# Attention: unscaled probabilities, with the inverse of the sums multiplied into the context

## The edit

The probabilities are transposed as the exponentials leave them. TensorE spreads one over the sums into rows (feature by token) with products of the broadcast column and the identity, in `work_bank`; ScalarE copies these rows to SBUF; and VectorE multiplies the context by them as it copies it from PSUM, which ScalarE did before without the multiplication.

```diff
+        inv_rows = sb("inv_rows", [P, S])
...
-                        pe.wait_ge(probs_ready, head(b, n, a, 1, 1))
+                        pe.wait_ge(exp_done, head(b, n, a, 3, 3))
...
+            def turn_inverse(b, n, free):
+
+                claim_work(free)
+                pe.wait_ge(inv_done, head(b, n, 1, 1, 1))
+                for c in range(CH):
+                    for a in range(2):
+                        mm = pe.matmul(work_bank[AD * a:AD * a + AD, c * P:(c + 1) * P],
+                                       inv_sums[n % 2][:, a, c:c + 1].broadcast_to([P, AD]), ident[:, :],
+                                       start=True, stop=True)
+                mm.then_inc(inv_turned, 1)
...
                 if before:
+                    turn_inverse(b, n - 1, pair(b, n + 1, 3, 2) if ahead else pair(b, n + this, 3, 0))
                     mix(b, n - 1)
                 if this:
                     turn(b, n, 0, (0, 1))
                 if ahead:
+                    if before:
+                        pe.wait_ge(inv_out, pair(b, n, 1, 0))
                     project_v(nxt, pair(b, n + 1, 3, 2))
...
             def exps(b, n, a):
                 if not (n == 0 and first_batch(b)):
                     act.wait_ge(turned, head(b, n, a, 3, -3))
+                    act.wait_ge(inv_done, head(b, n, a, 1, -1))
...
-                    act.wait_ge(mixed, pair(b, n, 1, 0))
-                    act.activation(ctx_t[:, :], ctx_bank[:, :], ACT.Copy).then_inc(ctx_out, 1)
+                    act.wait_ge(inv_turned, pair(b, n, 1, 0))
+                    act.activation(inv_rows[:, :], work_bank[:, :], ACT.Copy).then_inc(inv_out, 1)
...
-            def normalise(b, n, a):
+            def invert(b, n, a):
                 dve.wait_ge(exp_done, head(b, n, a, 3, 3))
-                dve.reciprocal(inv_sums[a][:, :], sums[a][:, :]).then_inc(inv_done, 1)
-                dve.wait_ge(inv_done, head(b, n, a, 1, 1))
-                for i in range(CH):
-                    cols = slice(P_AT[i], P_AT[i] + (i + 1) * P)
-                    last = dve.tensor_scalar(probs[a][:, cols], probs[a][:, cols], inv_sums[a][:, i:i + 1], None,
-                                             ALU.mult)
-                last.then_inc(probs_ready, 1)
+                dve.reciprocal(inv_sums[n % 2][:, a, :], sums[a][:, :]).then_inc(inv_done, 1)
+
+            def normalise(b, n):
+                dve.wait_ge(inv_out, pair(b, n, 1, 1))
+                dve.wait_ge(mixed, pair(b, n, 1, 1))
+                dve.tensor_tensor(out=ctx_t[:, :], in0=ctx_bank[:, :], in1=inv_rows[:, :], op=ALU.mult)\
+                    .then_inc(ctx_out, 1)
...
                 if this:
-                    normalise(b, n, 0)
+                    invert(b, n, 0)
                 if ahead:
                     cos_parts(job)
                 if this:
                     maxima(b, n, 1)
+                if before:
+                    normalise(b, n - 1)
                 if this:
                     turn_out(b, n, 0)
                 if ahead:
                     rotate((n + 1) % 2, job)
                 if this:
-                    normalise(b, n, 1)
+                    invert(b, n, 1)
```

More of the change, by code:

```diff
@@ L1041, in attention @@
         sums = [sb(f"sums{a}", [P, CH]) for a in range(2)]
-        inv_sums = [sb(f"inv_sums{a}", [P, CH]) for a in range(2)]
+        inv_sums = [sb(f"inv_sums{p}", [P, 2, CH]) for p in range(2)]
+        inv_rows = sb("inv_rows", [P, S])
         probs = [sb(f"probs{a}", [P, P_COLS]) for a in range(2)]
@@ L1064, in attention @@
         scores_ready, max_done, exp_done = sem("scores_ready"), sem("max_done"), sem("exp_done")
-        inv_done, probs_ready = sem("inv_done"), sem("probs_ready")
+        inv_done, inv_turned, inv_out = sem("inv_done"), sem("inv_turned"), sem("inv_out")
         turned, turn_out_dve, turn_out_act = sem("turned"), sem("turn_out_dve"), sem("turn_out_act")
@@ L1398, in _ @@
             dve.memset(eps[:, :], LN_EPS_BLOCK).then_inc(consts, 1)
-            dve.memset(inv_sums[0][:, :], 0.0).then_inc(summed, 1)
+            dve.memset(inv_sums[0][:, :, :], 0.0).then_inc(summed, 1)
             for half, part in enumerate(halves):
```

## The program it belongs to

```python
q = apply_rotary_emb(q, cos, sin)
k = apply_rotary_emb(k, cos, sin)
scores = jnp.einsum('bhid,bhjd->bhij', q, k) * scale
scores = jnp.where(causal, scores, -jnp.inf)
probs = jax.nn.softmax(scores, axis=-1)
out = jnp.einsum('bhij,bhjd->bhid', probs, v)
out = out.transpose(0, 2, 1, 3).reshape(batch, seq_len, NUM_HEADS * HEAD_DIM)
out = jnp.einsum('btd,od->bto', out, wo)
```

## Where the time went without the edit

| | before |
|---|---|
| median of 3 runs | 4082.1 us (4076.43 to 4084.17) |
| profiled execution, time | 4085.14 us |
| profiled execution, span | 4083.3 us |
| PE matmul, busy in the span | 3817.2 us (93%) |
| DVE (VectorE), busy | 2975.2 us (73%) |
| ACT (ScalarE), busy | 2653.3 us (65%) |
| POOL (GpSimd), busy | 483.6 us (12%) |
| mean granted TensorE clock | 0.964 |

### One profiled run, no edit

One profiled execution on the slowest core, in us unless ns is written; L12 is line 12 of the kernel. 1 busy time (PEld: TensorE's weight loads), 2 busy tenths in 40 slices (PEclk: granted clock), 3 DMA queues, 4 the chain that ended last, 5 costly groups with the idle time before them and its releaser, 6 DMA issues. The chain is left out here.

```text
span 4083.3 us, 75557 instructions
## 1 busy us (share of the span) xinstructions
PE 3817.2 (93%) x20775; PEld 1742.6 (43%) x20775; DVE 2975.2 (73%) x4752; ACT 2653.3 (65%) x5756; POOL 483.6 (12%) x1050
## 2 busy tenths in 40 slices
PE   4999999999999994999999997899999999999996
PEld 2333333333333332666666664333333333333332
DVE  4777777777777765888888887677777777777775
ACT  2677777777777772555555554477777777777774
POOL 0000000110100001211212211000000010010001
PEclk6899999999999997999999998699999999999998
DMA  4333333333333332111111111333333333333332
GB/s 95 64 67 65 62 67 62 65 66 65 65 63 62 66 67 80 38 43 43 45 42 44 44 42 46 64 62 66 65 63 66 63 66 65 65 65 64 62 66 54
DMA packets 209136, 247.74 MB, mean 61 GB/s; under 512 B 33610, under 2 KB 116062, under 8 KB 208990
## 3 DMA queue, kind: packets, MB, share of 16 engines
q1 hardware_dynamic: 208990, 246.07, 29.5%
HBM read 49.98 MB, written 8.27 MB: 14 GB/s over the span
## 5 line engine op out<-in xcount | busy, mean ns | idle before, releaser
L734 DVE TENSOR_REDUCE ffn_neg_max<-ffn_score 128x2 f32<-128x1024 f32 (+1 forms) x1920 | 1847.6, 1007 | 716.3 <-PE ffn_score L551 713.7
L639 ACT ACTIVATE ffn_probs<-ffn_shifted 128x512 f32<-128x512 f32 x3072 | 1668.8, 597 | 501.0 <-PE ffn_shifted L567 481.0
L567 PE MATMUL ffn_shifted<-ffn_queries,ffn_keys 50*128 50x512 f32 x3072 | 1290.8, 473 | 60.1 <-ACT ffn_probs L639 52.7
L551 PE MATMUL ffn_score<-ffn_keys,ffn_queries 48*128 48x512 f32 x3072 | 1142.2, 452 | 2.0 <-DVE ffn_neg_max L734 1.9
L551 PEld LDWEIGHTS ffn_score<-ffn_keys,ffn_queries 48*128 48x128 f32 x3072 | 498.5, 188 | 772.6 <-issue 383.3
L581 PE MATMUL ffn_mix<-ffn_probs,ffn_values 128*32 128x512 f32 x6144 | 822.6, 608 | 0.0
L567 PEld LDWEIGHTS ffn_shifted<-ffn_queries,ffn_keys 50*128 50x128 f32 x3072 | 511.7, 186 | 351.3 <-ACT ffn_probs L639 313.5
L1350 ACT ACTIVATE a_probs<-a_score,a_neg_max 128x128 f32<-128x128 f32 (+3 forms) x512 | 264.5, 526 | 232.9 <-DVE a_neg_max L1453 232.9
L848 POOL TENSOR_TENSOR ffn_neg_parts<-ffn_neg_max,ffn_zero 128x8 fp32r<-128x8 f32 x384 | 76.8, 200 | 2611.9 <-DVE ffn_neg_max L734 2611.9
L1231 PE MATMUL a_score<-a_k_rot,a_q_rot 128*128 128x128 f32 (+3 forms) x1024 | 347.2, 455 | 7.1 <-DVE a_k_rot L1446 6.5
L1453 DVE TENSOR_REDUCE a_neg_max<-a_score 128x1 f32<-128x128 f32 (+3 forms) x512 | 220.5, 482 | 66.6 <-PE a_score L1233 66.4
(11 more groups left out here) (141 smaller groups left out, 3671.5 us busy)
## 6 DMA issues: line engine op xcount, KB each, us to landing
ffn_keys<-ffn_k_parts SPq DMA_DIRECT2D x576, 128.0 KB, 3.8
ffn_queries<-ffn_q_parts SPq DMA_DIRECT2D x576, 128.0 KB, 3.8
a_q_swap<-a_q_raw SPq DMA_DIRECT2D x256, 64.0 KB, 2.0
a_k_swap<-a_k_raw SPq DMA_DIRECT2D x256, 64.0 KB, 2.0
ffn_w_qk<-folded_weights SPq DMA_DIRECT2D x96, 129.0 KB, 3.4
ffn_w_node<-folded_weights SPq DMA_DIRECT2D x96, 128.5 KB, 3.2
ffn_w_v<-folded_weights SPq DMA_DIRECT2D x96, 64.0 KB, 2.8
ffn_queries<-ffn_neg_rows SPq DMA_DIRECT2D x384, 8.0 KB
```

Of the source, the lines that this page charges most:

```text
L551: mm = pe.matmul(score_bank[i], q[rows, j % 4, i * P:(i + 1) * P].bitcast(F32R), k[rows, j % 4, :].bitcast(F32R), start=True, stop=True)
L567: pe.matmul(shifted_bank[i % 2][:, :], k[rows, h % 4, i * P:(i + 1) * P].bitcast(F32R), q[rows, h % 4, :].bitcast(F32R), start=True, stop= ...
L639: act.activation(probs[g][:, h % 4, i, :], shifted_bank[i % 2][:, :], ACT.Exp).then_inc(exp_done, 1)
L734: dve.tensor_reduce(neg_max[u % 2][:, col + n:col + n + width], score_pair[p][:, n * S:(n + width) * S].rearrange("p (c k) -> p c k", c=wi ...
```

## Expected

The prediction took TensorE to bound attention, the only stage changed: 77 us for the new products less 12 us recovered idle time gives +65 us. It forecast 4146 us, between 4110 and 4190, with a chance of 0.92 for slower.

## Measured

New time over old: 1.0123, so slower.

| | before | after |
|---|---|---|
| median of 4 runs | 4079.26 us (4075.85 to 4084.17) | 4130.49 us (4126.01 to 4134.79) |
| ratio | | 1.0123 (95% interval 1.0106 to 1.0141) |
| profiled span | 4083.3 us | 4124.2 us |
| PE matmul, busy | 3817.2 us (93%) | 3852.2 us (93%) |
| DVE, busy | 2975.2 us (73%) | 2852.0 us (69%) |

What follows compares the result with a forecast made beforehand.

Steps and rivals of the forecast that it cites:

- new products on the engine that sets the pace: Attention stage: TensorE sets the pace, matmuls busy 739.84 of 770 us, and gets eight new products per pair, 77 us.
- The size of the products: TensorE, per pair in attention: 0.93 us by columns, 1.55 by weight loads, estimated 1.2; 77 us over 64 pairs.
- What VectorE's relief gives back: Attention: worth only the time TensorE stands still for VectorE and ScalarE; 12 us recovered of 30 us idle.
- a wait of 0.30 us per stage: Output projection in attention: its loads wait less for the context, 12.7 us over 43 pairs before the change.
- The other wait that the prediction named: TensorE in attention: the inverse product covers the wait for the transposed probabilities, 20.5 us over 43 pairs.
- The new order that the prediction weighed: Attention: value projection and last transposes stand behind the inverse rows' copy and the multiplication; VectorE has time, no cost counted.

## Review

### Why the prediction came out right, and which of its terms were wrong

**The main cause, new products on the engine that sets the pace, was right.** The prediction said that TensorE bounds attention and that the eight products per pair of heads would lengthen it. In the trace after the change they take 0.92 us in each of 64 stages, 59 us. The kernel went from 4079.26 to 4130.49 us, 51 us slower (ratio 1.0106 to 1.0141), where 65 was forecast.

**The size of the products was set too high.** The prediction took 1.2 us per pair, between 0.93 by the columns and 1.55 by the weight loads. The columns decided: sixteen instructions of 128 columns take 0.92 us, and the loads of 64 columns hide behind them. The rate by the columns came from the context product, twelve instructions with 3072 columns in 1.40 us. The term was 59 us instead of 77. About eight of these fell into waits that stood there anyway. That can be read from the stretch between the first and the last output projection: 841.3 us with the products, the copy of their rows and the waits for them left out, 912.5 with the whole change. Of these 71 us, 20 lie at the returns of the loop (below), which leaves 51.

**What VectorE's relief gives back was set too low.** The prediction bounded it by TensorE's idle time, 30 us in 770, and counted 12. The bound held, the 12 was too low. With the scaling moved and the products left out, the kernel took 4057.39 us against 4076.57: 19 us faster, 13 to 28 by the interval, with an ordinary stage (the work for one pair of heads) at 13.25 us instead of 13.73. The largest part is a wait of 0.30 us per stage: the output projection stood behind ScalarE's copy of the context, which stood behind exponentials that waited for VectorE's maxima. The waits of the trace before, which the prediction quoted, had this to the digit (12.7 us over 43 pairs). The other 0.18 us lie between the output projection and the first scores behind it. The other wait that the prediction named, for the transposed probabilities (20.5 us over 43 pairs), gave back nothing without the products and 0.05 us per stage with them. The copy of the context now runs on VectorE and no longer stands behind the exponentials; whether that or the lighter VectorE ended the wait of 0.30 us is not shown. The new order that the prediction weighed, the value projection behind the copy of the inverse rows, cost nothing: it follows the transposes after 0.93 us, as before.

**What the prediction did not have is the return of the loop, about 20 us.** The products made TensorE's loop longer, from 1421 to 1693 instructions in one turn. The loop then no longer stays loaded: 46 instruction packets of 16 KB come in between 1790 and 2400 us where none came. After each of the six jumps back, TensorE stands still for 2.1 to 2.5 us; in the second of these gaps one such packet starts at 1875.1 us, 1.0 us after the jump, and TensorE goes on at 1877.6. Behind three of these gaps the granted clock was at its lower level (0.52 of full speed in a stretch of 3.5 us), which made the first scores 4.23 us long instead of 2.55; why behind these three stays open. The six stages took 105.0 us; at the 14.15 of the others they would have taken 84.9. Two runs show that it is the longer loop and not the new waits. With the loop of the changed kernel written out, so that nothing jumps, the gaps are gone and the kernel takes 4108.91 us. With nothing but fulfilled waits added to the kernel before, 1709 instructions in a turn, the same gaps of 2 to 3 us appear, ordinary stages stay at 13.74 us, and the kernel takes 4103.48 us against 4076.16. With half as many added, 1565 instructions in a turn, there was no gap; that kernel took 4095.69 us, as its ordinary stages grew to 13.93. Where the ends of the loop fall among the 16 KB blocks changed with its length; that rival was not tried.

The Trainium skill, in "Runtime: NRT & Kernel Launch", section "Instruction fetch mechanics", says that instructions are fetched in blocks of 16 KiB, that TensorE holds 2048 instructions, and that a jump to a target that isn't held forces a fetch before work goes on. The blocks and the stop agree with these traces (0.75 MB in 46 packets; 2.1 to 3.0 us idle). That page's capacity doesn't bound it here, as a loop of 1693 was already fetched anew; where between 1565 and 1693 the limit lies, and what sets it, stays open.

**The sum was right by errors that cancel.** 77 − 12 = 65 us was forecast. In place of it stand 59 for the products, about 8 of them hidden, 19 to 21 given back and about 20 for the returns, some 50 us. So the forecast came as near as it did partly by luck: without the returns the change would have cost about 30 us. With both loops written out it cost 36 (4108.91 for 4073.05). Of the 20 us, some 5 go to the slow clock (three stages of 18.2 to 18.4 us where the other three take 16.5 to 16.9) and the rest to the gaps; this was read from the stages and not tried alone.

### What to carry to other kernels

Work that moves from a relieved engine to the one that sets the pace costs its time there (here 0.92 us a stage, as its columns said). What the relief gives back is not simply the waits that name it: of two such waits here, 0.30 us a stage came back in full and 0.48 us hardly at all. Read both from the starts of the groups, since records can stretch: the same eight matmuls of the output projection count 1.16 us before and 1.06 after. Before adding instructions to a loop, count those of one turn on each engine and look whether the instruction queue is silent in the loop: if it is, the next few hundred instructions can cost microseconds at each return, as 288 instructions of fulfilled waits did here without any new work. Writing the loop out is a cheap way to find that out.

### What the runs showed of the hardware

A loop of TensorE can stay loaded and is then not fetched again: none of the runs with 1421 to 1565 instructions in a turn had a packet on queue 8 in the loop, those with 1693 and 1709 had 46 and 47. VectorE did the reverse: with 288 instructions in a turn the loop drew 26 packets of 8 KB on queue 14, with 245 none. That these belong to VectorE is inferred: of the other engines' loops none became shorter (ScalarE's went from 309 to 325 instructions and drew none, so 288 is no limit common to these engines). Straight-line code, fetched throughout (33 packets on queue 8 in the same stretch), ran without such a gap where the loop had returned. There 0.54 MB came for 8487 instructions of TensorE, and 0.46 MB for 7320 with the loop of the kernel before written out, 63 to 64 bytes for each, so queue 8 is TensorE's.

Products with 64 weight columns for the two halves of a bank ran two at a time: their matmuls start in pairs, 2 to 7 ns apart, so that sixteen of them take 0.92 us, as long as eight transposes with 128 weight columns (0.93).

A gap of 2 to 3 us on TensorE was joined or followed in some cases by a stretch at the lower level of the granted clock (0.50 to 0.52, 1.2 GHz). It lasted about 3.4 us in the changed kernel, where the return stage took some 1.7 us more than behind a gap without it. In the kernel that got 288 more instructions of fulfilled waits it lasted 6.8 us in two of three cases, and the query projection and the first scores there took some 2.8 us more (6.25 and 6.36 us, where 3.51 were usual behind a gap).
